# First attention: maxima sent in two halves of eight heads, row products spread over the iteration, projections four batches ahead

### What does this kernel compute?

```python
def _L0_xattn_ref(query, key, value, encoding, Wq, bq, Wk, bk, Wv, bv, Wm, bm):   # 16 batches of [128, 256], H = 16, HD = 8
    q = proj(Wq, bq, query).reshape(b, HD, H, n)
    k = proj(Wk, bk, key).reshape(b, HD, H, n)
    v = proj(Wv, bv, value).reshape(b, HD, H, n)
    q = rotary(encoding, q); k = rotary(encoding, k)       # t * freqs[0] + rotate_half(t) * freqs[1]
    scores = jnp.einsum('bdhn,bdhm->bhnm', q, k) / np.float32(np.sqrt(HD))
    prob = jax.nn.softmax(scores, axis=-1)
    x = jnp.einsum('bhnm,bdhm->bdhn', prob, v)
    return jnp.einsum('oi,bin->bon', Wm, x.reshape(b, d_model, n)) + bm[None, :, None]

x = x + jnp.tanh(g_xattn[0]) * _L0_xattn_ref(_layernorm(x), ctx, ctx, ...)
x = x + jnp.tanh(g_ffn[0])   * _L0_ffn_ref(_layernorm(x), ...)      # 32 experts
x = x + jnp.tanh(g_xattn[1]) * _L1_xattn_ref(_layernorm(x), ctx, ctx)
x = x + jnp.tanh(g_ffn[1])   * _L1_ffn_ref(_layernorm(x), ...)
```

### What does the change do?

`Kst` and `Qst` keep their three slots. The maxima of a batch are split, transposed and sent in two halves of eight heads with a semaphore each, the first late in the iteration before and the second early in the batch's own iteration. The 16 row products of an iteration stand one at a time between scores, values, projections and output, and VectorE runs the normalisation of the batch before between them, in three steps. The query and key projections are made four batches ahead instead of three, those of the values two ahead. The load of a stack becomes a queue step of its own (`unstack`), which stands ahead of the next batch's store. The key stacks are loaded by six DMAs instead of three with a broadcast source. Loops shrink from four turns to three, with the last batches written out.

```diff
-K_RUNS = ((0, 0, 3), (3, 1, 2), (5, 2, 1))
+K_RUNS = tuple((t, j, 1) for t, (i, j) in enumerate(TERMS))
+AHEAD, V_AHEAD, X_AHEAD = 4, 2, 5
 def front_units(b):
-    rows = [("row", h) for h in range(L0_HEADS)] if b + 1 < B else []
-    out = ["out"] if b >= 1 else []
-    a = b + 3 < B
-    return rows + out + (["max"] if b + 1 < B else []) + (["qk", "v", "rot"] if a else [])
+    def rows(first, last):
+        return [("row", h) for h in range(first, last)] if b + 1 < B else []
+    q, v = b + AHEAD < B, b + V_AHEAD < B
+    return (rows(0, 3) + (["v"] if v else []) + rows(3, 5) + ["max1"] + rows(5, 6) + (["qk"] if q else []) + rows(6, 7)
+            + (["rot"] if q else []) + rows(7, 10) + (["out"] if b >= 1 else []) + rows(10, 13)
+            + (["max0"] if b + 1 < B else []) + rows(13, 16))
...
-        neg_parts = tmp("neg_parts", [128, 3, 32], BF16)
-        max_rows = tmp("max_rows", [96, 128], BF16)
+        neg_parts = tmp("neg_parts", [128, 2, 3, 16], BF16)
+        max_rows = tmp("max_rows", [48, 2, 128], BF16)
...
             def stack(b, rb):
                 slot = rb % 3
                 hold(sp, split_ready, b + 1)
                 if rb >= 3:
-                    hold(sp, scores_ready, b * 8 - 16)
+                    hold(sp, stack_ready, b * 144 - 288)
+                if rb >= 1:
+                    hold(sp, stack_stored, b * 16)
                 sp.dma_start(st_scratch[slot]..., parts[:]...).then_inc(stack_stored, 16)
+
+            def unstack(b, rb):
+                slot = rb % 3
+                if rb >= 3:
+                    hold(sp, scores_ready, b * 8 - 16)
                 hold(sp, stack_stored, b * 16 + 16)
...
             def iteration(b, rb):                      # the DMA queue
                 if rb + 3 < B:
-                    stack(b + 3, rb + 3)
+                    unstack(b + 3, rb + 3)
+                if rb + AHEAD < B:
+                    stack(b + AHEAD, rb + AHEAD)
...
             def iteration(b, rb):                      # GpSimd
+                if rb + AHEAD < B:
+                    parts_of = split(pool, nc.gpsimd, b + AHEAD, ...)
+                    next(parts_of)                     # rotation: three operations
                 if rb + 1 < B:
-                    split_max(b + 1, rb + 1, ... ("row", L0_HEADS - 1) ...)
-                if rb + 3 < B:
-                    split(pool, nc.gpsimd, b + 3, rb + 3, ...)
+                    split_max(b + 1, 0, ... ("row", 7) ...)
+                if rb + AHEAD < B:
+                    for _ in parts_of:
+                        pass
+                if rb + 1 < B:
+                    split_max(b + 1, 1, ... ("row", 15) ...)
...
             def iteration(b, rb):                      # ScalarE
-                for c in range(8):
-                    ...                                # exponential c; after c == 1 load_ctx, normalize (b + 3)
-                maxima(b + 1, ...); copy_qk(b + 3, ...) with copy_v(b + 3, ...) between its halves
+                exponentials(b, rb, 0)
+                exponentials(b, rb, 1)
+                copy_v(b + V_AHEAD, rb + V_AHEAD, unit(rb, "v"), b, rb)
+                exponentials(b, rb, 2)
+                maxima(b, rb, 1, unit(rb, "max1"), b, rb)
+                exponentials(b, rb, 3)
+                copy_qk(b + AHEAD, rb + AHEAD, (unit(rb, "qk"), unit(rb, "rot")), b, rb)
+                load_ctx(b + X_AHEAD, rb + X_AHEAD)
+                normalize(b + X_AHEAD, rb + X_AHEAD)
+                exponentials(b, rb, 4)
+                exponentials(b, rb, 5)
+                exponentials(b, rb, 6)
+                maxima(b + 1, rb + 1, 0, unit(rb, "max0"), b, rb)
+                exponentials(b, rb, 7)
...
             def iteration(b, rb):                      # VectorE
-                read_rows(unit(rb, ("row", 0)), b + 1, rb + 1, b, rb)
-                read_out(unit(rb, "out"), b - 1, b, rb)
-                normalise(b, rb)
+                steps = normalise(b - 1, rb - 1)
+                rows(0, 3)
+                next(steps)
+                rows(3, 5)
+                next(steps)
+                rows(5, 6)
+                for _ in steps: pass
+                rows(6, 10)
+                read_out(unit(rb, "out"), b - 1, b, rb)
+                rows(10, 16)
...
             def scores(b, rb, c):                      # TensorE
-                if c == 0:
-                    pe.wait_ge(max_ready, b * 16 + 16)
+                if c % 4 == 0:
+                    pe.wait_ge(max_ready[c // 4], b * 16 + 16)
...
             def iteration(b, rb):
-                after = ((2, 3), (4, 5), (6, 7), (8, 9), (10, 11), (12, 13), (14,), (15,))
-                rows((0, 1))
-                for c in range(8):
-                    scores(b, rb, c)
-                    rows(after[c])
-                    if c in (3, 5):
-                        values(b, rb, (c - 3) // 2)
-                values(b, rb, 2); write_out(...); values(b, rb, 3)
-                write_max(...); write_q(b + 3, ..., 0, ...); write_v(b + 3, ...); write_q(b + 3, ..., 1, ...)
+                rows((0,)); scores(b, rb, 0); rows((1,)); scores(b, rb, 1); rows((2,))
+                write_v(unit(rb, "v"), b + V_AHEAD, rb + V_AHEAD, b, rb)
+                rows((3,)); scores(b, rb, 2); rows((4,))
+                write_max(unit(rb, "max1"), b, 1, b, rb)
+                scores(b, rb, 3); rows((5,)); write_q(b + AHEAD, ..., 0, ...); rows((6,)); write_q(b + AHEAD, ..., 1, ...)
+                rows((7,)); values(b, rb, 0); rows((8,)); scores(b, rb, 4); rows((9,)); scores(b, rb, 5)
+                write_out(unit(rb, "out"), b - 1, rb - 1, b, rb)
+                rows((10,)); values(b, rb, 1); rows((11,)); scores(b, rb, 6); rows((12,)); scores(b, rb, 7)
+                write_max(unit(rb, "max0"), b + 1, 0, b, rb)
+                rows((13,)); values(b, rb, 2); rows((14, 15)); values(b, rb, 3)
```

More of the change, by code:

```diff
@@ L53, in front_units @@
 def front_units(b):
-    rows = [("row", h) for h in range(L0_HEADS)] if b + 1 < B else []
-    out = ["out"] if b >= 1 else []
-    a = b + 3 < B
-    return rows + out + (["max"] if b + 1 < B else []) + (["qk", "v", "rot"] if a else [])
+    def rows(first, last):
[4 more added lines that the diff above has]
+            + (["max0"] if b + 1 < B else []) + rows(13, 16))
 def front_reader(name):
     return "dve" if name == "out" or name[0] == "row" else "act"
-PROLOGUE = ["qk", "rot", "v"] * 3 + [("row", h) for h in range(L0_HEADS)] + ["max"]
+PROLOGUE = (["qk", "rot", "v"] * 2 + ["qk", "rot"] * 2 + [("row", h) for h in range(L0_HEADS)] + ["max0"])
 FRONT = PROLOGUE + [u for b in range(B) for u in front_units(b)] + ["out"]
@@ L271, in program @@
         stack_stored = sem("stack_stored"); stack_ready = sem("stack_ready")
-        max_step = sem("max_step"); max_split = sem("max_split"); max_ready = sem("max_ready")
+        max_step = sem("max_step"); max_split = sem("max_split"); max_ready = [sem(f"max_ready{i}") for i in range(2)]
         scores_ready = sem("scores_ready"); exp_done = sem("exp_done"); pv_done = sem("pv_done")
@@ L389, in program @@
         LOOP0 = range(1, 4)
-        TURNS0 = 4
+        TURNS0 = 3
         def ring_count(g):
@@ L441, in stack @@
                 if rb >= 1:
-                    hold(sp, stack_ready, b * 96)
+                    hold(sp, stack_ready, b * 144)
                 for q, (st, runs) in enumerate(((Qst, Q_RUNS), (Kst, K_RUNS))):
@@ L445, in stack @@
                         rows = slice(L0_HD * t, L0_HD * (t + n))
-                        part = st_scratch[slot][q, i:i + n] if q == 0 else st_scratch[slot][q, i:i + 1].broadcast_to([n, L0_HD, L0_HEADS * D])
                         sp.dma_start(st[rows, slot, :, :].rearrange("p h n -> p (h n)"),
[L448 to L452, removed]
+                                     st_scratch[slot][q, i:i + n].rearrange("i d x -> (i d) x")).then_inc(stack_ready, 16)
+            for b in range(3):
+                stack(b, b)
+                unstack(b, b)
+            stack(3, 3)
             def iteration(b, rb):
                 if rb + 3 < B:
-                    stack(b + 3, rb + 3)
+                    unstack(b + 3, rb + 3)
+                if rb + AHEAD < B:
+                    stack(b + AHEAD, rb + AHEAD)
             iteration(0, 0)
@@ L461, in _ @@
                     iteration(turn * 3 + rb, rb)
+            for b in range(10, B):
+                iteration(b, b)
             sp.wait_ge(front_used, LAST0)
@@ L583, in _, with split_max @@
             nc.gpsimd.memset(Qst[:, 1:3].rearrange("p s h n -> p (s h n)").bitcast(FP32), 0.0).then_inc(stacks_cleared, 1)
-            def split_max(b, rb, last_row):
-                s0 = b * 4
+            def split_max(b, half, last_row):
+                s0 = b * 8 + 4 * half
                 hold(pool, front_used, last_row)
-                nc.gpsimd.tensor_scalar(neg_max[:], row_max[:].rearrange("p h t -> p (h t)"), -1.0, None,
```

(184 more changed lines are left out.)

29 lines of the change are left out of this document (18 added, 11 removed).

### What did one profiled run look like?

The page is one execution under the profiler, slowest core; times in us unless marked ns, Lnnn a source line. Parts: engine busy times, 40 slices in busy tenths (PEclk is TensorE's granted clock), DMA queues, the critical chain, the costliest instruction groups (busy, mean ns, idle before and its releaser), DMA issues. The chain is left out here.

```text
span 1148.3 us, 18519 instructions
## 1 busy us (share of the span) xinstructions
PE 947.4 (83%) x6113; PEld 672.2 (59%) x6135; DVE 748.5 (65%) x1319; ACT 421.8 (37%) x688; POOL 367.3 (32%) x483
## 2 busy tenths in 40 slices
PE   3689779778866659999999999999995467777997
PEld 3255446545544447777777777777774245545775
DVE  6667567667756564788568856885456558875454
ACT  4155446445536213222222222222223134435543
POOL 7444353444414312322222222222227233223000
PEclk9599899889887869999999999999997589999999
DMA  6322322232211110101010101000003889870011
GB/s 181 85 47 60 82 60 67 60 80 56 51 43 42 44 44 1 43 1 44 1 43 0 43 0 43 0 27 13 1 1 111 90 92 99 97 73 3 1 37 37
DMA packets 60617, 54.57 MB, mean 48 GB/s; under 512 B 17166, under 2 KB 58414, under 8 KB 59026
## 3 DMA queue, kind: packets, MB, share of 16 engines
q1 hardware_dynamic: 56674, 51.37, 22.9%
q10 hardware_dynamic: 3888, 2.49, 0.8%
HBM read 30.85 MB, written 9.47 MB: 35 GB/s over the span
## 5 line engine op out<-in xcount | busy, mean ns | idle before, releaser
L656 POOL TENSOR_TENSOR hid_lo<-hid,hid_hi 128x512 fp32r<-128x512 f32 x96 | 126.2, 1315 | 362.3 <-ACT hid_hi L906 362.3
L1071 DVE TENSOR_REDUCE row_max<-psum 128x2 f32<-128x512 f32 x256 | 160.8, 684 | 76.5 <-PE psum L1536 76.0
L1641 PE MATMUL psum<-XT_hi,wgu_hi 128*128 128x512 f32 x384 | 165.8, 432 | 0.0
L839 ACT ACTIVATE probs<-psum 128x1024 f32<-128x1024 f32 x128 | 125.1, 1022 | 106.1 <-PE psum L1564 106.0
L1642 PE MATMUL psum<-XT_lo,wgu_hi 128*128 128x512 f32 x384 | 152.5, 397 | 0.0
L1643 PE MATMUL psum<-XT_hi,wgu_lo 128*128 128x512 f32 x384 | 152.5, 397 | 0.0
L1536 PE MATMUL psum<-Kst,Qst 96*128 96x256 bf16 x512 | 100.4, 310 | 59.5 <-DMA Kst<-st_scratch 56.6
L914 ACT ACTIVATE silu_g<-psum 128x512 f32<-128x512 f32 x96 | 57.6, 600 | 230.5 <-PE psum L1643 230.4
L1300 DVE TENSOR_TENSOR gated<-psum,silu_g 128x512 f32<-128x512 f32 x96 | 66.1, 688 | 91.7 <-PE psum L1643 70.4
L1307 DVE TENSOR_TENSOR hid<-psum,gated 128x512 f32<-128x512 f32 x96 | 66.3, 691 | 60.0 <-PE psum L1728 42.4
L1536 PEld LDWEIGHTS psum<-Kst,Qst 96*128 96x128 bf16 x512 | 48.6, 108 | 90.8 <-issue 40.6
(11 more groups left out here) (289 smaller groups left out, 1725.8 us busy)
## 6 DMA issues: line engine op xcount, KB each, us to landing
st_scratch<-parts SPq DMA_DIRECT2D x16, 384.0 KB, 2.8
Qg<-parts_g SPq DMA_DIRECT2D x48, 128.0 KB, 6.0
Kg<-parts_g SPq DMA_DIRECT2D x48, 128.0 KB, 6.4
Qst<-st_scratch SPq DMA_DIRECT2D x16, 192.0 KB
Kst<-st_scratch SPq DMA_DIRECT2D x16, 192.0 KB
raw_gu<-_L_ffn_gate_up_proj_dram SPq DMA_DIRECT2D x32, 96.0 KB, 2.0
raw_d<-in_L_ffn_down_proj_dram SPq DMA_DIRECT2D x16, 192.0 KB, 2.9
X<-in_x_dram SPq DMA_DIRECT2D x4, 512.0 KB, 4.7
```

The costliest lines, as they stand in the source:

```text
L656: nc.gpsimd.tensor_tensor(hid_lo[:, rs % 3, :], hid[:, rs % 2, :], hid_hi[:, rs % 3, :].bitcast(FP32), ALU.subtract).then_inc(hid_lo_done, 1)
L839: nc.scalar.activation(probs[:, (c // 2) % 2, 2 * (c % 2):2 * (c % 2) + 2, :], pair, ACT.Exp, scale=float(L0_HD) ** -0.5).then_inc(exp_don ...
L1071: nc.vector.tensor_reduce(row_max[:, h, :], front_bank(n + h).rearrange("p (t m) -> p t m", t=2), AX.X, ALU.max).then_inc(front_used, 1)
L1641: mm(out_ap, w_hi_ap, m_hi, start=first, stop=False)
```

### How long did it take before?

| | before |
|---|---|
| time, median of 3 runs | 1154.66 us (1154.61 to 1157.0) |
| profiled execution, its own time | 1150.09 us |
| its span | 1148.3 us |
| PE busy, whole span | 947.4 us (83%) |
| DVE busy, whole span | 748.5 us (65%) |
| row maxima on DVE (L1071) | 160.8 us busy, 76.5 us idle before them |
| row products on PE (L1536) | 100.4 us busy, 59.5 us idle before them, 56.6 us of it ended by the load of `Kst` |

### Did it help?

Slower: a run takes 2.6% more time than it did.

| | before | after |
|---|---|---|
| time, median | 1155.52 us (1154.61 to 1157.0) | 1184.36 us (1181.61 to 1192.24) |
| ratio to before | | 1.0259, 95% interval 1.0206 to 1.0313 |
| span of the profiled execution | 1148.3 us | 1184.8 us |
| first attention, start of the span to the first output update on VectorE | 78.7 us | 91.2 us |
| first to fourteenth output update (13 iterations) | 264.2 us, 20.3 each | 279.3 us, 21.5 each |

The kernel became 2.6% slower. The three parts of the last rows add up to 36.2 us (12.5 + 15.1 + 8.6); the two spans differ by 36.5, so the later stages hardly moved. (The medians lie closer, 28.8 us apart, than the two executions that were profiled.)

A forecast was written before the change was run, and what follows sets the result against it. The prediction took seven stalls for the late key load in the first attention as the bound. Seven pairs saving 8.0 us give 56, less 3 for TensorE hold-ups: about 53 us gained, 1102 us, between 1086 and 1121.

The forecast's parts named there:

- the seven stops for the key load: First attention, about one per pair of iterations: engines idle until the late key stack lands; all seven expected to go.
- this may hold TensorE up by some tenths in each iteration: First attention: waiting for the row maxima before an iteration's first scores was expected to cost little; 3 us taken off.
- the chain of the maxima: Before the next iteration's first scores: GpSimd rotation, three operations of 1.26 us, then transpose, copy, DMA issue of 0.77 us.
- 16.4 us for an iteration without a stop: First attention: 22.57 us less a 6.13 us stall, taken for both iterations of a pair.
- a pair: Two successive first-attention iterations, forecast to fall from 40.9 to 32.9 us, saving 8.0, in seven pairs 56 us.
- The strongest way to the other side: Maxima chain or shared banks stretch 14 iterations from 20.5 to 22.5 us, adding 28: about 1183 us; chance of slower 0.04.
- a turn of banks: First attention: the strict turn of three shared banks might stretch every iteration, from 20.5 to 22.5 us.

### Why was the prediction wrong?

**Main cause.** The first half of the maxima is sent at the very moment when the stack loads are released, and its 12 KB share the DMA engines with their 768 KB. In the thirteen iterations that load a stack it took 4.6 to 8.6 us from issue to use, against 3.1 us where no load ran, and TensorE idled 44.8 us for it (50.1 with the prologue). The waits cost clock as well: from the first to the fourteenth output update the same matrix products were busy 221.0 us at a granted clock of 0.90, and 203.9 us at 0.98 where the loads brought a sixteenth of their bytes. With these small loads the kernel took 1127.81 us, 57 us less than the 1184.36 us measured; with the load held back until that half had landed, 1154.96 us. Alone, the 51 packets of that DMA passed within 1 us; among the loads they were strewn over 4 us (202.6 to 206.6). The last load of a stack has no store behind it, and there the maxima still took 6.5 us.

The Trainium skill, page "DMA: Bandwidth & Descriptors", section "Queues, rings and completion order", says that each DMA engine takes turns between the queues that have work for it, a packet at a time. The trace agrees: the maxima have a queue of their own, and still their packets came a few at a time (11, 6, 15 and 19 in four microseconds) among those of the loads and of the store. Why the first of them passed only 3.3 us after the issue, against 1.4 alone, no run here shows.

**Right: the seven stops for the key load go.** The row products idled 59.5 us before them in the kernel before, and 14.1 after. The earlier projection does give the load the iteration it needs.

**Failed: "this may hold TensorE up by some tenths in each iteration".** This is the step that turned the sign. The prediction had the chain of the maxima right (rotation on GpSimd, split, transpose, copy, DMA) and gave 3 us for it all; it priced the DMA by its issue of 0.77 us and did not ask what else is on the DMA engines then. In place of some tenths TensorE waited 44.8 us in thirteen iterations, 3.4 us each in the mean. The trace before had a hint: where the maxima went out right behind a load (the key load issued from 198.2 to 200.0 us, the maxima at 200.5), TensorE was waiting for that load until 208.2 anyway, so a late landing of the maxima cost nothing there. The change frees the load from the split of its own batch; now the end of the scores releases it in each iteration, just where the first half of the maxima is sent and soon needed.

**Mis-sized: 16.4 us for an iteration without a stop.** With a sixteenth of the load's bytes an iteration took 17.1 us. The 0.7 us are 9 us over 13 iterations. The trace of the kernel before had them: 16.4 us is the work of the iteration that ends in a stop (186.38 to 208.95 us, less 6.13), and the next one, which ends in none, took 17.8 us (208.95 to 226.78). Their mean is 17.1. The prediction took the shorter for both, so that a pair was to lose 8.0 us, more than the 6.1 to 6.6 us of its one stop.

**Left out: start and end.** The first output update came 12.5 us later. Some 5 us of that are the same collision: with a sixteenth of the load's bytes the update came at 86.1 us instead of 91.2. Another part is a queue order: the first exponentials stood behind normalisation factors that GpSimd now computes after the split of the fourth batch (ready at 60.4 us, scores made by 55.7). With these factors computed first, that update came 2.8 us earlier; but where the load was held back as well, they changed nothing in it (87.5 us, against 87.4 with the load held back alone). The rest of the 12.5 us, with the query and key projections of one more batch in the prologue's way, was not taken apart. At the end the reductions for the last stage, 8 us on VectorE, now come ahead of the normalisation of batch 14, and TensorE stood still for it:

```profile
386.75 1.94 PE L1654 MATMUL psum<-probs,Vst 128*32 128x256 f32 x16 [6.92 <-DVE heads_out L1143]
```

With the load held back, the factors first and the reductions behind that normalisation the kernel took 1143.33 us, 12 us below the 1154.96 us with the load held back alone. The traces show the gain at the end: from the fourteenth output update to the last it took 23.4 us instead of 31.6.

**The sum.** Forecast was 53 us faster, measured 29 us slower. By the two traces, loop, start and end cost 15 + 12.5 + 8.6 us. For the loop, 13 iterations at 16.4 us would have taken 213 us and took 279: of these 66 us the bytes of the load account for 57 (279.3 less the 222.7 with small loads), the longer iteration for 9. The strongest way to the other side had been named with almost the measured time (1183 us), as a chain or a turn of banks that stretches every iteration; the iteration did stretch to 21.5 us, by one link of that chain, the DMA. That this time nearly met the measured one is chance: it reckoned 28 us for the loop, which lost 15, and nothing for start and end, which lost 21.

**Open.** The loads are enough to delay the maxima; how much the store of 384 KB that mostly follows them adds was not separated (6.5 us without it, 4.6 to 8.6 with it). Nor was a kernel tried that loads all bytes and in which neither half of the maxima meets a load.

### What carries over to other kernels?

A small DMA on the critical path is priced by what is in flight beside it, not by its issue: list the large transfers that the same event releases, and keep them apart in time. When a load is moved so as not to be late, look for what it now runs beside; moving it once more, behind the first half of the maxima, took back 29 us but passed the collision on to the second half. A change of pipeline depth also reorders the prologue and the last iteration: read those two queues, engine by engine, as part of the sum.

### What did the runs show of the hardware?

The same 384 KB of each key stack cost 30 us more over the kernel when it came in three loads with a broadcast source (1214.72 us) than in six plain ones (1184.36 us), although issuing the three took less of the queue (1.85 us against 2.27); the maxima beside them then took 8.6 us from issue to use at the median, against 7.7.

The Trainium skill, page "DMA: Bandwidth & Descriptors", section "Why a DMA increments its semaphore by 16 and not by 1", says that a DMA runs on the largest number of engines up to 16 that divides the slowest dimension of both sides. By that rule a piece of eight rows would use eight engines and a broadcast piece of three or two copies as few as three or two, an estimate from the shapes alone; no run here shows which engines a transfer used.
